# Linear attention: the output product with stationary queries, and the channel mean taken out of the weights

## What was changed

The output product has the transposed queries as stationary operand (128 channels of q by 128 positions) and M's 64 columns moving: four matmuls for each one before, and the result has the positions on partitions at once. The first transpose (`positions_out`), the bias on ScalarE over channels and VectorE's mean and subtraction (`deviation`) are gone. Instead G and the bias are centred over the output channels once, on VectorE at the start; ScalarE copies the raw product out of PSUM, and GpSimd adds the centred bias, which now lies along the free axis.

```diff
+        G, g_mean = sb("G", [S, H0, S]), sb("g_mean", [S, H0])
+        bout, b_mean = sb("bout", [P, S]), sb("b_mean", [P, 1])
...
-                sp.dma_start(bout[S * half:S * half + S, :], ins["bout0"]).then_inc(s["w_in"], 16)
+            sp.dma_start(bout[:, :], ins["bout0"][None, :].partition_broadcast(P)).then_inc(s["w_in"], 16)
...
             def channel_norm(t):
+                pool.wait_ge(s["raw"], t + 1)
+                nc.gpsimd.tensor_tensor(dev[:, :, :], dev[:, :, :], bout[:, :].unsqueeze(1).to_broadcast([P, UN, S]),
+                                        ALU.add).then_inc(s["dev"], 1)
                 pool.wait_ge(s["dev"], t + 1)
                 nc.gpsimd.tensor_tensor(sq[:, :, :], dev[:, :, :], dev[:, :, :], ALU.mult).then_inc(s["sq"], 1)
...
-            def deviation(t):
-                yt = out_ps[:, :].rearrange("p (n m) -> p n m", m=S)
-                dve.wait_ge(s["ytr"], t + 1)
-                nc.vector.reduce_sum(cmean[:, :], yt, AX.X).then_inc(s["csum"], 1)
-                dve.wait_ge(s["csum"], t + 1)
-                nc.vector.tensor_scalar(cmean[:, :], cmean[:, :], 1.0 / S, None, ALU.mult).then_inc(s["cmean"], 1)
-                dve.wait_ge(s["cmean"], t + 1)
-                nc.vector.tensor_tensor(dev[:, :, :], yt, per_channel(cmean), ALU.subtract).then_inc(s["dev"], 1)
...
                 for i in range(4, UN):
                     key_max(t + 1, 1 - u, i)
-                    if i == 6 and ends:
-                        deviation(t - 1)
                 query_shift(t + 1, 1 - u, 0)
...
+            dve.wait_ge(s["gmm"], 1)
+            by_head = mt_ps[0:S, :].rearrange("p (h m) -> p h m", h=H0)
+            nc.vector.reduce_sum(g_mean[:, :], by_head, AX.X).then_inc(s["gsum"], 1)
+            nc.vector.reduce_sum(b_mean[:, :], bout[:, :], AX.X).then_inc(s["bsum"], 1)
...
+            nc.vector.tensor_scalar(g_mean[:, :], g_mean[:, :], 1.0 / S, None, ALU.mult).then_inc(s["gmean"], 1)
+            nc.vector.tensor_scalar(b_mean[:, :], b_mean[:, :], 1.0 / S, None, ALU.mult).then_inc(s["bmean"], 1)
...
+            nc.vector.tensor_tensor(G[:, :, :], by_head, g_mean[:, :].unsqueeze(2).to_broadcast([S, H0, S]), ALU.subtract)\
+                .then_inc(s["g"], 1)
+            nc.vector.tensor_scalar(bout[:, :], bout[:, :], b_mean[:, 0:1], None, ALU.subtract).then_inc(s["bcen"], 1)
             dve.wait_ge(s["w_hi"], 1)
...
-            nc.scalar.copy(G[:, :, :], mt_ps[0:S, :].rearrange("p (h m) -> p h m", h=H0)).then_inc(s["g"], 1)
...
-            def biased(t):
+            def raw_out(t):
                 c.wait_alone("act", act, s["out"], t + 1)
-                nc.scalar.activation(y[:, :], out_ps[:, :], ACT.Identity, bias=bout[:, 0:1]).then_inc(s["y"], 1)
+                nc.scalar.copy(dev[:, :, :], out_ps[:, :].rearrange("p (n m) -> p n m", m=S)).then_inc(s["raw"], 1)
...
             def output(t, b, r):
...
-                mm = nc.tensor.matmul(out_ps[own(b), :], M[:, KC * b + r, :], qT[:, KC * b + r, :],
-                                      start=r == 0, stop=r == KC - 1)
+                for n in range(KC):
+                    mm = nc.tensor.matmul(out_ps[:, P * n + S * b:P * n + S * b + S],
+                                          qT[:, KC * b + r, P * n:P * n + P], M[:, KC * b + r, :],
+                                          start=b == 0 and r == 0 and n == 0, stop=r == KC - 1, skip_group_check=True)
...
-            def positions_out(t):
-                pe.wait_ge(s["y"], t + 1)
-                for n in range(KC):
-                    tr = nc.tensor.transpose(out_ps[:, P * n:P * n + P], y[:, P * n:P * n + P], c.ident[:, :])
-                tr.then_inc(s["ytr"], 1)
...
                         if i < KC:
                             output(t - 1, 1, i)
-                        if i == 6:
-                            positions_out(t - 1)
                         if i == UN + 2:
                             back(t - 1)
```

More of the change, by code:

```diff
@@ L1581, in stage_linear @@
                        "lg kmax kexp qmax qsub qexp qsum "
-                       "qrcp q krow tk ktev kc kcev mt mtev tq qdev out y ytr csum cmean dev sq vsum veps2 rstd2 z ztr added")
+                       "qrcp q krow tk ktev kc kcev mt mtev tq qdev out raw dev sq vsum veps2 rstd2 z ztr added "
+                       "gsum gmean bsum bmean bcen")
     UN = 2 * KC
@@ L1591, in stage_linear @@
         wv, wo = sb("wv", [DH0, H0, S]), sb("wo", [DH0, H0, S])
-        G = sb("G", [S, H0, S])
-        bout, gain = sb("bout", [P, 1]), sb("gain", [P, 1])
+        G, g_mean = sb("G", [S, H0, S]), sb("g_mean", [S, H0])
+        bout, b_mean = sb("bout", [P, S]), sb("b_mean", [P, 1])
+        gain = sb("gain", [P, 1])
         cx, cxt = sb("ctx", [P, 2, D]), sb("cxt", [P, 2, KC, P])
@@ L1606, in stage_linear @@
         M = sb("M", [P, UN, S])
-        y = sb("y", [P, D])
         dev, sq = (sb(x, [P, UN, S]) for x in ("dev", "sq"))
-        cmean, cvar, crstd = (sb(x, [P, UN]) for x in ("cmean", "cvar", "crstd"))
+        cvar, crstd = (sb(x, [P, UN]) for x in ("cvar", "crstd"))
         a_ps = [pb(f"a{i}") for i in range(3)]
@@ L1693, in Bpart @@
                 channel_norm(t)
+            pool.wait_ge(s["bcen"], 1)
             steps(pool, A, Bpart, pair)
@@ L1822, in end @@
             def end(t):
-                for part in (deviation, variance, add):
+                for part in (variance, add):
                     part(t)
@@ L1830, in Bpart @@
                 end(t)
-            dve.wait_ge(s["w_in"], 160)
+            dve.wait_ge(s["w_in"], 144)
+            dve.wait_ge(s["gmm"], 1)
+            by_head = mt_ps[0:S, :].rearrange("p (h m) -> p h m", h=H0)
+            nc.vector.reduce_sum(g_mean[:, :], by_head, AX.X).then_inc(s["gsum"], 1)
+            nc.vector.reduce_sum(b_mean[:, :], bout[:, :], AX.X).then_inc(s["bsum"], 1)
+            dve.wait_ge(s["gsum"], 1)
+            dve.wait_ge(s["bsum"], 1)
+            nc.vector.tensor_scalar(g_mean[:, :], g_mean[:, :], 1.0 / S, None, ALU.mult).then_inc(s["gmean"], 1)
+            nc.vector.tensor_scalar(b_mean[:, :], b_mean[:, :], 1.0 / S, None, ALU.mult).then_inc(s["bmean"], 1)
+            dve.wait_ge(s["gmean"], 1)
+            dve.wait_ge(s["bmean"], 1)
+            nc.vector.tensor_tensor(G[:, :, :], by_head, g_mean[:, :].unsqueeze(2).to_broadcast([S, H0, S]), ALU.subtract)\
+                .then_inc(s["g"], 1)
+            nc.vector.tensor_scalar(bout[:, :], bout[:, :], b_mean[:, 0:1], None, ALU.subtract).then_inc(s["bcen"], 1)
             dve.wait_ge(s["w_hi"], 1)
@@ L1842, in _ @@
                 act.sem_inc(s[x], LEAD[x])
-            act.wait_ge(s["w_in"], 160)
+            act.wait_ge(s["w_in"], 144)
             nc.scalar.copy(w_hi[:, :, :], wqk[:, :, :]).then_inc(s["w_hi"], 1)
-            act.wait_ge(s["gmm"], 1)
-            nc.scalar.copy(G[:, :, :], mt_ps[0:S, :].rearrange("p (h m) -> p h m", h=H0)).then_inc(s["g"], 1)
             def context_rounded(t, u):
@@ L1901, in pair @@
                     if i == 4 and not isinstance(t, int):
-                        biased(t - 1)
+                        raw_out(t - 1)
                 kc_out(t, 0)
@@ L1920, in Bpart @@
                     queries_out(t, i)
-                biased(t)
+                raw_out(t)
             steps(act, A, Bpart, pair)
@@ L1928, in _ @@
                 pe.sem_inc(s[x], LEAD[x])
-            pe.wait_ge(s["w_in"], 160)
+            pe.wait_ge(s["w_in"], 144)
             for h in range(H0):
@@ L2088, in Bpart @@
                 outputs(t, 1)
-                positions_out(t)
                 back(t)
@@ L2141 @@
         "wout0": a["L0_xattn_Wout"].T.reshape(H0, DH0, S).transpose(1, 0, 2),
-        "bout0": a["L0_xattn_b_out"].reshape(S, 1),
+        "bout0": a["L0_xattn_b_out"],
         "g0": a["L0_xattn_g"].reshape(S, 1),
```

## What the kernel has to compute

```python
def _L0_xattn_ref(x, context, Wq, Wkv, Wout, b_out, g):
    q = einsum('oc,bcn->bon', Wq, x)
    k, v = split(einsum('oc,bcn->bon', Wkv, context), 2, axis=1)
    q = softmax(split_heads(q), axis=-2) * scale      # over the 64 dims of a head
    k = softmax(split_heads(k), axis=-1)              # over the positions
    ctx = einsum('bhdn,bhen->bhde', k, v)
    out = einsum('bhde,bhdn->bhen', ctx, q).reshape(b, h * e, n)
    out = einsum('oc,bcn->bon', Wout, out) + b_out[None, :, None]
    mean = jnp.mean(out, axis=1, keepdims=True)
    var = jnp.var(out, axis=1, keepdims=True)
    return (out - mean) * rsqrt(var + 1e-05) * g

x = x + _L0_xattn_ref(_layernorm(x), ctx_4096, ...)
```

## Baseline

| what | value |
|---|---|
| measured time, median of 3 | 3828.93 us (3827.89 to 3833.85) |
| the profiled execution's own span | 3835.5 us |
| this block in it, from the first matmul of weights to the last addition | 454 to 1115 us |
| one tile in the loop (start of output product to that of the next tile, 786.81 to 825.44) | 38.63 us |
| TensorE / VectorE / ScalarE / GpSimd busy, of 510 us from 580 to 1090 | 470.8 / 400.9 / 290.5 / 168.8 us |
| granted TensorE clock in that stretch | 0.99 |
| GpSimd's wait for `lin_dev` before `lin_sq` | 163.2 us over 14 tiles |
| VectorE from the first query shift (773.66) to the end of the context remainder | idle 0.40 us (for logits) and 0.55 us (for ScalarE) |
| the first query logits of that tile, last matmul | starts at 773.14, lasts 0.40 us |
| the last tile's 8 output matmuls, back to back | 5.42 us |
| the last tile: transposes start, mean starts, deviation ends | 1105.81, 1106.51, 1108.13 us |
| first tile: remainder of the weights, of the context (VectorE), first logits (TensorE) | start at 455.36, 457.44, 459.11 us |
| the product G: last matmul ends | 456.2 us |

### Profiler output for the unedited kernel

How to read it: one execution, slowest core, us unless ns; L and a number is a source line. 1 busy time by engine, 2 the same in 40 slices (tenths; PEclk the granted TensorE clock), 3 DMA queues, 4 the chain that set the end, 5 groups by cost and what they waited for, 6 DMA issues and landing times. The chain is left out here.

```text
span 3835.5 us, 51359 instructions
## 1 busy us (share of the span) xinstructions
PE 3421.5 (89%) x16992; PEld 2625.8 (68%) x16992; DVE 2030.5 (53%) x3313; ACT 1240.1 (32%) x2647; POOL 1025.9 (27%) x793
## 2 busy tenths in 40 slices
PE   5999789999967869999999999968699999999977
PEld 4888544444436558887888888756588888888744
DVE  6444488888736544455544554454544444444453
ACT  2222255555522112333332332311223333333311
POOL 1333123333310223133232323223422221222120
PEclk8999899999988979999999999989799999999966
DMA  4333400000001011111111111000211111111001
GB/s 139 98 97 95 133 12 16 11 11 16 11 6 66 36 42 33 43 36 46 36 30 44 36 46 31 19 9 3 61 36 55 46 36 54 46 45 45 14 15 44
DMA packets 168740, 162.92 MB, mean 42 GB/s; under 512 B 10576, under 2 KB 142288, under 8 KB 162144
## 3 DMA queue, kind: packets, MB, share of 16 engines
q1 hardware_dynamic: 168672, 162.07, 13.8%
HBM read 123.24 MB, written 38.80 MB: 42 GB/s over the span
## 5 line engine op out<-in xcount | busy, mean ns | idle before, releaser
L843 DVE TENSOR_TENSOR X<-X,at_ps_wo 128x512 f32<-128x512 f32 x256 | 175.8, 687 | 813.9 <-PE at_ps_wo L731 813.9
L731 PE MATMUL at_ps_wo<-at_wo_hi,at_ot_hi 128*128 128x512 f32 x1024 | 434.0, 424 | 82.7 <-DVE at_ot_lo L831 82.7
L675 PE MATMUL at_ps_q<-at_xt_hi,at_wq_hi 128*128 128x512 f32 x1024 | 426.9, 417 | 19.0 <-POOL at_wq_lo L633 19.0
L788 ACT CAST at_ot_hi<-at_ps_pv 128x512 fp32r<-128x512 f32 x256 | 150.1, 586 | 876.6 <-PE at_ps_pv L718 876.3
L675 PE MATMUL at_ps_q<-at_xt_lo,at_wq_hi 128*128 128x512 f32 x1024 | 405.0, 396 | 0.0
L675 PE MATMUL at_ps_q<-at_xt_hi,at_wq_lo 128*128 128x512 f32 x1024 | 404.5, 395 | 0.0
L731 PE MATMUL at_ps_wo<-at_wo_hi,at_ot_lo 128*128 128x512 f32 x1024 | 404.3, 395 | 0.0
L731 PE MATMUL at_ps_wo<-at_wo_lo,at_ot_hi 128*128 128x512 f32 x1024 | 403.4, 394 | 0.0
L653 POOL TENSOR_TENSOR at_prob<-at_prob,at_rc 128x1024 f32<-128x1024 f32 x64 | 121.9, 1904 | 878.0 <-DVE at_rc L871 878.0
L695 PE MATMUL at_ps_sc<-at_k,at_q 128*128 128x64 f32 x2048 | 353.6, 278 | 1.7 <-ACT at_q L776 1.7
L695 PEld LDWEIGHTS at_ps_sc<-at_k,at_q 128*128 128x128 f32 x2048 | 306.2, 193 | 21.0 <-ACT at_q L776 2.9
(11 more groups left out here) (274 smaller groups left out, 7022.3 us busy)
## 6 DMA issues: line engine op xcount, KB each, us to landing
at_v_raw<-v_scratch SPq DMA_DIRECT2D x256, 128.0 KB, 3.0
v_scratch<-kv_vsb SPq DMA_DIRECT2D x32, 512.0 KB, 3.6
kT_scratch<-kv_kts SPq DMA_DIRECT2D x32, 512.0 KB, 4.1
at_wq_raw<-wq_dram SPq DMA_DIRECT2D x16, 1024.0 KB, 5.0
at_k<-kT_scratch SPq DMA_DIRECT2D x64, 256.0 KB, 2.7
at_wo_raw<-wo_dram SPq DMA_DIRECT2D x16, 1024.0 KB, 5.4
kv_kts<-wkv_dram SPq DMA_DIRECT2D x4, 1024.0 KB, 5.8
kv_ct<-ctxT_dram SPq DMA_DIRECT2D x16, 256.0 KB, 4.4
```

Of the source, the lines that this page charges most:

```text
L675: mm = nc.tensor.matmul(q_ps[h % 2][:, :, :], w[:, r, h, :], x[:, r, 512 * (j % SLOTS):512 * (j % SLOTS) + 512], start=r == 0 and i == 0, ...
L731: mm = nc.tensor.matmul(wo_ps[:, :], x[:, t % 2, h, :], w[:, h, :], start=h == 0 and i == 0, stop=h == GROUP - 1 and i == 2)
L788: nc.scalar.copy(by_sequence(ot_hi, t), pv_of_tile).then_inc(s["othi"], 1)
L843: nc.vector.tensor_tensor(tile, tile, wo_ps[:, :], ALU.add).then_inc(s["xacc"], 1)
```

## Forecast, written ahead of the run

TensorE and VectorE were taken to hold each tile in turn, so only an earlier first query shift shortens it. The sum was 3828.9 - 8.4 (14 tiles) + 1.8 (ends) = 3822 us, range 3812 to 3832.

## On the chip

The kernel needs nearly the same time, 0.33% more.

| | before | changed |
|---|---|---|
| time, median | 3828.93 us (3826.34 to 3834.22) | 3846.02 us (3839.80 to 3847.67) |
| ratio to before | | 1.0033, 95% interval 1.0018 to 1.0047 |
| span of the profiled execution | 3835.5 us | 3844.2 us |
| this block's last addition to x starts at | 1114.2 us | 1099.6 us |
| first attention block, its first to its last addition to x (start to start) | 1075.2 us | 1103.4 us |

The kernel is slower by 0.33%. (The medians themselves lie 0.45% apart; the ratio with its interval is what is quoted from here on.) Yet the block that was changed ends 14.6 us earlier, and the loss arises 350 us later, in a block whose source did not change.

A forecast was written before the change was run, and what follows sets the result against it.

The forecast's parts named there:

- the terms named for the ends: Changed block's start and end: last products 5.4 to about 8 us, previous tile's +0.5, norm chains 2.6 less, centring +1.5; stated +1.8.
- The rival that the prediction put first: In the loop, four narrow matmuls cost 1.38 us, three such products add 1.1 a tile: 3841 us; chance of slower 0.09.
- the 1.0 us of the sum: Output product in each tile: four narrow matmuls estimated at 1.0 us against 1.01 for the wide one, nearly neutral.
- The step between starts: Matmuls of the same form in attention go from one start to the next in 0.25 us, used to price the narrow ones.
- The gain of a tile: Steady-state tile of 38.6 us: the first query shift starts earlier, saving 0.6 us a tile, 8.4 us over 14 tiles.
- the removed transposes: Four transposes on TensorE before the first query logits; removing them brings those logits 0.53 us forward.
- the mean ahead of the first query shift: Three channel-mean operations hold VectorE from 771.52; without them and the transposes the shift starts near 773.05, not 773.66.

## Afterwards

### Why the prediction was wrong

- **What was predicted.** 3822 us (3812 to 3832), from a sum over the changed block alone: 0.6 us less for each of 14 tiles and 1.8 us more at the ends (the terms named for the ends add up to 2.0; nothing hangs on the difference). Measured: 3846.02 us, ratio 1.0033, outside that range, and slower where faster was the forecast.
- **The step that failed: the rest of the program was taken to be unchanged.** The sum had terms for the changed block alone and put nothing, without a reason, for what comes behind it. The main cause of the outcome is that TensorE's 352 additional instructions (four narrow matmuls in place of each wide one, less the transposes) moved the unchanged loop of the first attention block against the 16 KB blocks in which its instructions are fetched. Before, the loop stayed where it had been fetched, with 36 fetches in the whole program; with the change every pass fetched it again, 91 in all. TensorE then stood still without a releaser in the attention block (24.5 us in 12 waits), its granted clock fell to about half for some microseconds after the stops (0.53 over 6 us after two of them), and the block took 1103.4 us in place of 1075.2.
- **What shows it.** 32 semaphore increments put into TensorE's stream at the start of the changed block, with nothing else altered, brought 37 fetches, 1075.0 us for the attention block and 3816.22 us, ratio 0.9961 (0.9948 to 0.9973). 96 of them put into the kernel before, with nothing of the change (96 is 352 modulo 256), brought 90 fetches, 1101.7 us and 3862.01 us, ratio 1.0085; 4.9 us of that are the increments' own time at the block's start. Placement thus costs 26 to 28 us by itself. Eight increments at the same place in the changed kernel did not help (91 fetches, 3846.21 us). That fits the count of blocks: the loop is 1593 instructions, 6.22 blocks of 256, and touches seven blocks or eight by where it begins; the exact place of the blocks' edges, between the positions with 8 and with 32, is open.
- **How the 28.2 us divide.** For the same attention block TensorE was busy 1019.9 us in place of 1003.0, at a mean granted clock of 0.97 in place of 0.99: 16.9 us. Its idle time grew by 11.3 us: 24.5 us of stops came, and the wait for VectorE's remainder ahead of the output product fell from 72.2 to 59.0 us. With eight increments, where the same matmuls took 1012.9 us, the shares were 9.9 and 16.8 us.
- **The Trainium skill bears on this.** "Runtime: NRT & Kernel Launch", section "Instruction fetch mechanics", gives TensorE 128 KiB for instructions, refilled in blocks of 16 KiB, and warns that a taken branch to a target outside the current two-page window makes the sequencer wait for a fetch. The 16 KB blocks agree with 91 fetches of 1.49 MB, and the changed kernel's stops, which return once a pass and lie beside fetches (at 1720.5 and 1724.1 us in one pass), agree with the warning. Its remark that there is no cache to benefit from does not describe this case: the kernel before ran six passes of a loop of 1593 instructions (102 KB) without one fetch, and only the misplaced loop had to be fetched in every pass.
- **The rival that the prediction put first was the wrong one.** It priced four narrow matmuls in the loop at 1.38 us, from their mean busy time in attention, and gave 3841 us, near the measured time by accident. The four take 0.84 us from start to start in the stretch that matters, less than the 1.0 us of the sum. The step between starts was the better price, and still too high, perhaps because it was taken where matmuls of one column alternate with them; this was not tried.
- **The gain of a tile was mis-sized: 1.6 us and not 0.6.** The prediction let a tile gain only the removed transposes and the mean ahead of the first query shift. A tile fell from 38.63 to 37.02 us. The place was right: TensorE's stretch from the first key logits to the first query logits went from 13.71 us (797.85 to 811.56) to 12.37 (754.88 to 767.25), of which 0.53 are the transposes that are gone and 3 x 0.17 the three output products in it, which had been taken as neutral. The other 0.3 us are shorter steps around them. VectorE's own stretch gave the rest, about 0.3 us.
- **The mean's part of that was next to nothing.** With the narrow product, the mean left on VectorE, the bias omitted and the 32 increments in place, a tile took 37.0 to 37.1 us as well, and the kernel 3807.77 us, ratio 0.9935 (0.9919 to 0.9952). In the kernel before, the mean waited 1.80 us for the transposes and delayed the first query shift by little: the shift started 0.83 us after its logits did, and 0.75 us with the change. Read from the product directly, the mean fits where VectorE waits for logits. Centring the matrix up front bought no time in the loop and put the first logits 2.4 us later (1.5 had been predicted).
- **The ends.** The last tile's products take 7.3 us, read from the kernel with the narrow product alone (about 8 predicted, 5.4 before). GpSimd's addition of the bias takes 1.26 us there, where 1.04 was assumed. The step from the end of the products to the last addition is 8.1 us (1091.47 to 1099.61), against 9.3 (1104.95 to 1114.22): 1.1 us less, 1.3 predicted. All this is small beside the fetches and the tile's gain; the whole block ends 14.6 us earlier.

### What to carry to other kernels

Count the instructions that a change adds to an engine, and look at every later loop of that engine whose length is near what stays resident (here a loop of 6.22 blocks of 16 KB, which stayed while it touched seven blocks and, by the count, did not when it touched eight): such a loop can lose more than the change gains, in a block that was not touched. Compare the number of instruction fetches in the two profiles first; idle time with no releaser between matmuls of one group, returning once a pass, is its mark, and a few dozen cheap instructions ahead of the loop tell whether placement is the cause. And before taking work off an engine, see whether it was the work or its wait that held the chain.

### What the hardware showed that was not expected

- A loop of 1593 TensorE instructions runs six passes without a fetch in one place (36 fetches in all) and needs nine fetches a pass in another (91 in all), for 26 to 28 us over the block.
- After such a stop of 1.8 and 2.3 us the granted clock was 0.53 over the next 6 us, with 1.00 in the 20 us before and the 13 us after.
- Four 128x128 by 64-column fp32 matmuls in a row take 0.84 us from start to start, one with 64-column weights and 512 moving columns takes 1.01 us between its neighbours; yet at the end of the block, where eight of the wide ones follow each other, they take 5.42 us, 0.68 us each.
- Semaphore increments on TensorE are not free: 96 of them moved the first logits by 4.9 us although 18 us of waiting lay ahead. TensorE had then shown no work for 24.2 us before its first matmul, so an estimate is 0.25 us for one.
